# First-layer blocks taken ahead: four 32-column matmuls in place of one of the full array

**Profile.** One profiled execution on the slowest core, in us unless ns is written; L12 is line 12 of the kernel. 1 busy time (PEld: TensorE's weight loads), 2 busy tenths in 40 slices (PEclk: granted clock), 3 DMA queues, 4 the chain that ended last, 5 costly groups with the idle time before them and its releaser, 6 DMA issues.

```text
span 186.7 us, 3359 instructions
## 1 busy us (share of the span) xinstructions
PE 173.4 (93%) x1336; PEld 50.3 (27%) x1337; DVE 161.1 (86%) x226; ACT 79.8 (43%) x121; POOL 96.2 (52%) x102
## 2 busy tenths in 40 slices
PE   7696999899999999999989999899998999997994
PEld 2242444222222222222212222222121222221462
DVE  1786999699999999999999999999999999994200
ACT  4449799326743591223133462213214553116211
POOL 4788777777777777877777787772000000000000
PEclk9889999999999999999999999999999999999999
DMA  5999999110000000110000100110000000000000
GB/s 152 350 395 406 409 405 383 39 17 14 13 14 16 14 14 11 14 18 11 14 14 14 14 14 11 18 14 9 0 4 0 0 0 4 0 0 0 0 4 0
DMA packets 8376, 13.19 MB, mean 71 GB/s; under 512 B 2573, under 2 KB 6033, under 8 KB 7977
## 3 DMA queue, kind: packets, MB, share of 16 engines
q1 hardware_dynamic: 5136, 11.29, 15.9%
q0 software_dynamic: 3072, 1.58, 5.2%
q10 hardware_dynamic: 152, 0.11, 0.2%
HBM read 12.97 MB, written 0.00 MB: 69 GB/s over the span
## 4 chain that ended last, share of the span: by engine, by line
DVE 46%; PE 40%; DMA 5%; ACT 3%; issue 3%; SPq 1%; ACTq 0%
DVE prod L623 29%; PE y_ps L730 11%; DVE prod L627 10%; PE y_ps L688 9%; PE z_ps L742 8%; PE y_ps L760 5%; DMA scratch<-in_small 5%; DVE scratch L640 5%; PE y_ps L783 2%; PE y_ps L819 2%; PE y_ps L815 2%; DVE emb_t L609 2%; PE z_ps L688 1%; ACT scratch L493 1%; ACT y_ps L573 1%
## 5 line engine op out<-in xcount | busy, mean ns | idle before, releaser
L460 POOL DMA_INDIRECT gathered<-in_table,rows_sb x96 | 95.0, 990 | 29.2 <-issue 29.0
L623 DVE TENSOR_TENSOR prod<-y_ps,emb_t 128x1024 f32<-128x1024 f32 (+1 forms) x107 | 91.0, 893 | 2.7 <-PE y_ps L730 2.6
L730 PE MATMUL y_ps<-emb_t,m_sb 32*128 32x512 f32 x400 | 57.0, 639 | 4.7 <-DVE prod L623 3.7
L529 ACT COPY y_copy<-y_ps 128x512 f32<-128x512 f32 x50 | 29.3, 587 | 73.7 <-PE y_ps L730 73.6
L742 PE MATMUL z_ps<-prod,sel_z_sb 128*32 128x512 f32 x400 | 53.1, 604 | 0.0
L627 DVE TENSOR_TENSOR prod<-y_copy,emb_t 128x512 f32<-128x512 f32 x50 | 33.9, 679 | 0.0
L688 PE MATMUL y_ps<-onehot,scratch 128*32 128x512 bf16 x374 | 25.0, 399 | 3.4 <-DVE onehot L603 3.4
L730 PEld LDWEIGHTS y_ps<-emb_t,m_sb 32*128 32x128 f32 x400 | 15.9, 183 | 44.9 <-issue 30.0
L603 DVE TENSOR_SCALAR onehot<-scratch,row_of_sb 128x2048 bf16<-128x2048 int16 (+1 forms) x36 | 24.2, 735 | 3.9 <-ACT scratch L493 2.1
L760 PE MATMUL y_ps<-z_sb,w_sb 128*128 128x512 f32 x48 | 27.0, 645 | 0.0
L519 ACT COPY emb_t<-emb_t 32x512 f32<-32x512 f32 (+1 forms) x30 | 18.5, 616 | 1.4 <-DVE emb_t L609 0.8
(11 more groups left out here) (40 smaller groups left out, 50.9 us busy)
## 6 DMA issues: line engine op xcount, KB each, us to landing
prod<-in_ids_rows SPq DMA_DIRECT2D x3, 1024.0 KB, 9.1
m_sb<-in_m_in SPq DMA_DIRECT2D x6, 512.0 KB, 9.1
w_sb<-in_w SPq DMA_DIRECT2D x1, 1792.0 KB
gathered<-in_table,rows_sb POOLq DMA_INDIRECT x96, 2.4
scratch<-in_small SPq DMA_DIRECT2D x2, 640.0 KB, 7.4
scratch<-in_small SPq DMA_DIRECT2D x2, 512.0 KB, 6.4
w_sb<-in_w SPq DMA_DIRECT2D x1, 512.0 KB
m_sb<-in_m_in SPq DMA_DIRECT2D x1, 128.0 KB, 10.7
```

The source lines that it names most:

```text
L460: pool.indirect_dma_start(out=gathered[:, g, u, :], out_offset=None, in_=table[:, :], in_offset=bass.IndirectOffsetOnAxis(ap=rows_sb[:, GA ...
L529: nc.scalar.copy(y_copy[:, m % COPY_SLOTS, :], y_ps[:, bank(m, COPIED), :]).then_inc(y_copied, 1)
L623: nc.vector.tensor_tensor(prod[:, m % PROD_SLOTS, t:t + n, :], y_ps[:, bank(m, t):bank(m, t) + n, :], emb, ALU.mult).then_inc(prod_ready, 1)
L730: mm = nc.tensor.matmul(y_ps[:, bank(m, t), :], m_sb[DIM * t:DIM * t + DIM, m, :], emb_t[DIM * t:DIM * t + DIM, x // CH, :], start=True, s ...
```

**Old kernel.**

- time, median of 3 runs: 188.63 us (188.6 to 189.96)
- time of the profiled execution: 188.51 us
- its span: 186.7 us
- TensorE matmuls busy: 173.4 us (93%)
- VectorE busy: 161.1 us (86%)
- ScalarE busy: 79.8 us (43%)
- chain that ended last: VectorE 46%, TensorE 40%, DMA 5%, ScalarE 3%
- first-layer blocks (L760), matmuls: 48 in the trace for 24 in the program, 27.0 us busy
- sums (L742), matmuls: 400 in the trace for 200 in the program, 53.1 us busy

**Reference program.**

```python
e = jnp.stack([tbl_0[ids[:, 0]], ..., tbl_39[ids[:, 39]]], axis=1)    # 512 x 40 x 32
iidx, jidx = jnp.triu_indices(40, k=1)                                # 780 pairs
z = jnp.einsum('bpd,pde,bpe->bp', e[:, iidx, :], bilinear_matrices, e[:, jidx, :])
h = jnp.concatenate([z, dense_ctx], axis=1)                           # 512 x 796
h = jnp.maximum(h @ W_top1 + b_top1, 0.0)                             # 796 -> 512
h = jnp.maximum(h @ W_top2 + b_top2, 0.0)                             # 512 -> 256
y = h @ W_top3                                                        # 256 -> 1
```

**Modification.** Each block of 128 hidden units is computed by four matmuls with 32 columns of the weights each. Each writes its 32 partitions of the same PSUM bank, in the column tiles that the sums use. What is waited for, the order of the steps and who reads the bank are the same.

```diff
-                mm = nc.tensor.matmul(y_ps[:, bank("ahead", r, n), :], w1_sb[:, zc, P * n:P * n + P], z_sb[:, zc, :],
-                                      start=(zc == ROUNDS[r][0]), stop=(zc == ROUNDS[r][-1]))
+
+                for q in range(CH):
+                    at = P * n + DIM * q
+                    mm = nc.tensor.matmul(y_ps[DIM * q:DIM * q + DIM, bank("ahead", r, n), :], w1_sb[:, zc, at:at + DIM],
+                                          z_sb[:, zc, :], start=(zc == ROUNDS[r][0]), stop=(zc == ROUNDS[r][-1]))
                 if zc == ROUNDS[r][-1]:
                     mm.then_inc(ahead_ready, 1)
```

**Predicted.** TensorE and VectorE were taken as almost equally loaded, VectorE setting the end for most of the time. Up to 0.80 plus up to 0.10 us gave at most 0.90; 0.6 off 188.5 gave 187.9 us, range 187.1 to 189.0.

**After the run.** The edit saved 1.2% of the run time.

The changed kernel takes 186.99 us (median of 6 runs, 186.73 to 187.27). The kernel before took 189.94 us beside it (6 runs, 188.60 to 190.18); the ratio is 0.988 with a 95% interval of 0.984 to 0.991. Timed a second time, the ratio is 0.995 (0.992 to 0.998). The ratios leave out executions more than 1.5% above the fastest of the same kernel: none in the first comparison, four of the kernel before in the second. The changed kernel is faster. That the two ratios differ I put down to the look-ups at the start, which the change leaves as they are and which take 12.0 us in some profiles and 13.5 us in others. Four of the first six runs of the kernel before stood at 189.9 to 190.2 us, where two of the profiled executions with the longer look-ups stand (189.95 and 190.16 us, of two kernels of the experiments); the kernel before itself was not profiled with them.

The account below looks back on a forecast made before the run.

Parts of the forecast that it names:

- The saving of a block: First-layer block behind a sum group: 1.05 us falls to 0.85 us, 0.20 us less, over 24 blocks 4.8 us of TensorE time.
- most of TensorE's saving would turn into waiting for VectorE: Most of the 4.8 us becomes TensorE idle time, because it then waits for VectorE to free banks.
- at most 0.9 us on the end: What can reach the end is VectorE's idle time, from 46 to 60 and 145 to 168 us: at most 0.90 us.
- The first stretch: From 46 to 60 us, TensorE full, VectorE idle for 1.19 us: four blocks give up to 0.80 us.
- The stretch from 145 to 168 us up to 0.10: Near the end, VectorE is idle for 0.10 us only, so up to 0.10 us can reach the end.
- a chance of 0.08: Whole kernel: the chance given to a result faster by over 1%.
- 0.85: Whole kernel: the chance given to a time within 1% of the kernel before.
- The rival: All 24 blocks: no overlap, 1.25 us each, 4.8 us on top, about 190.2 us; no own chance, slower by over 1% 0.07.

**Why the prediction was half right.**

The gain has one main cause: a block in four 32-column pieces has the tiling of the sum group in front of it, and costs TensorE 0.19 to 0.20 us less. Six of the 24 blocks lie where TensorE sets the pace in the changed kernel, and these give the 1.2 us that the kernel gained. The saving of a block was forecast in size and reason (1.05 us down to 0.85 us, the cost of a second sum group behind a first) and measured as 1.06 down to 0.86 us. I call what is saved the changeover between two tilings, and three measurements of the traces support it. Two sum groups back to back take 1.92 us where one takes 1.06, so a group without a changeover costs 0.86 us. The full-array float32 matmuls of the first layer's last four blocks, two for each block, start 0.43 us apart once they follow each other (their weight loads, L786, at 172.32 and 172.75 us in the timeline of the changed kernel further down), so that a full block without a changeover also costs 0.86 us: the full array is not slower in itself. And with all blocks as two pieces of 64 columns, sum and block took 2.00 us, against 2.05 us with the full array and 1.86 us with 32 columns. The Trainium skill, page "TensorEngine Tiling (Array Packing)", section "Key Properties", says that changing the tiling mode, not just the tile, drains TensorE; the 0.14 us between 2.00 and 1.86 us agree, with 64 and 32 columns as two modes. What the array does in that time no run shows, nor was the number of pieces varied apart from their width.

That most of TensorE's saving would turn into waiting for VectorE was right. The prediction put 4.8 us on TensorE and at most 0.9 us on the end; with only the sixteen middle blocks in pieces the length from the point where TensorE takes over from VectorE to the end stayed as it was (144.77 us before, 144.79 us then), and TensorE was merely idle for longer.

The first stretch, 46 to 60 us, was also right: its four blocks of 0.20 us were allowed up to 0.80 us. Three of them lie on the chain of waits, and with only the first chunk's blocks in pieces that length fell by 0.62 us, to 144.15 us.

The step that failed is the end. "The stretch from 145 to 168 us up to 0.10" was read off VectorE's idle time, and it was 0.6 us: with only the last four blocks in pieces the length fell by 0.57 us, to 144.20 us. The chain of waits of the kernel before has TensorE's lines almost without a break from 141.58 to 167.77 us, with six blocks on it; the prediction did not use it. Nor would it have given the answer alone: 6 x 0.20 = 1.2 us is too much, because at the first three of these blocks VectorE is close behind and holds the chain of the changed kernel, up to 156.03 us. Two things were wrong in the prediction's reading. The smaller is that VectorE's idle time was too low. Its records overlap, 0.68 us long at steps of 0.60 us, so that a gap of up to 0.08 us does not show; by starts, VectorE gains 0.25 us here (its last pair of multiplications starts 1.42 us earlier, its addition near 139 us 1.17 us). The larger is that the end waits for TensorE's queue and not for VectorE's last products. Timeline of the kernel before:

```profile
167.79 1.82 DVE L623 TENSOR_TENSOR prod<-y_ps,emb_t 128x512 f32<-128x512 f32 x2
...
169.74 0.81 PE L776 MATMUL y_ps<-warm_sb 128*128 128x512 bf16 x3 [0.16 <-DVE prod L623]
169.99 2.14 ACT L573 COPY y_ps<-scratch 128x512 f32<-128x512 f32 x4 [1.61 <-remote]
...
170.48 1.06 PE L742 MATMUL z_ps<-prod,sel_z_sb 128*32 128x512 f32 x8
...
172.07 0.57 ACT L533 COPY z_sb<-z_ps 128x512 f32<-128x512 f32 x1
```

and of the changed kernel:

```profile
166.37 1.81 DVE L623 TENSOR_TENSOR prod<-y_ps,emb_t 128x512 f32<-128x512 f32 x2
...
167.96 0.81 PE L779 MATMUL y_ps<-warm_sb 128*128 128x512 bf16 x3 [0.16 <-issue]
...
168.84 1.07 PE L742 MATMUL z_ps<-prod,sel_z_sb 128*32 128x512 f32 x8
...
170.30 0.57 ACT L533 COPY z_sb<-z_ps 128x512 f32<-128x512 f32 x1
...
172.32 0.19 PEld L786 LDWEIGHTS y_ps<-z_sb,w_sb 128*128 128x128 f32 x1 [0.24 <-issue]
...
172.75 0.19 PEld L786 LDWEIGHTS y_ps<-z_sb,w_sb 128*128 128x128 f32 x1 [0.24 <-issue]
```

TensorE opens the four PSUM banks of the first layer with a matmul of zeros each (L776, in the changed kernel L779), behind the last sums in its own queue; only then can ScalarE copy what was summed ahead into them, 2.14 us for four copies, and only behind those does it copy the last chunk of `z`. The last sum, which waits for VectorE's last product, ends at 171.54 us before and at 169.91 us after, 0.53 and 0.39 us ahead of the start of ScalarE's copy of `z` (L533). So VectorE's last products had time in hand. The profile of the kernel before does name VectorE as what released the opening (0.16 <-DVE prod L623), but the program waits there for no more than the first of these two multiplications, and in the changed kernel the opening starts at 167.96 us, before the two are over (166.37 + 1.81 = 168.18 us). The opening moved by 169.74 - 167.96 = 1.78 us with TensorE: the 0.55 us from ahead of the blocks, the 0.59 us of the first stretch, and 0.64 us behind it, of which 0.58 us are the last three blocks; VectorE's last multiplications moved by 1.42 us.

In sum 0.6 us were forecast and 1.25 us came. The time of 186.99 us lies 0.1 us below the range, which began at 187.1 us. The change alone would have left it inside: 188.51 us less 1.25 us is 187.3 us. So where the time fell was in part the luck of the start. The rest of the 2.95 us between the first two medians I put down to the start of the kernel, not to the change: of the 1.8 us between the two profiles, 0.55 us lie ahead of the first block, and twelve more runs gave a ratio of 0.995. By the first ratio, 0.988, the outcome is one that was given a chance of 0.08, by the second, 0.995, one that was given 0.85. The rival, quarters that do not overlap with the sum in front and cost 1.25 us a block, with 190.2 us, did not come about.

**What to carry to other kernels.**

Where small matmuls of one tiling alternate with full-array ones, the changeover is a cost of its own, here 0.14 to 0.20 us, and a block can be cut to the tiling of its neighbour to save one. What an engine's saving is worth is read stretch by stretch from whose line the chain of waits holds there, and from how close the next engine is behind: nine blocks lay on the chain of the kernel before, and six gave their 0.20 us. At a hand-over near the end, follow what the next stage really waits for, since it can be the emptied queue of one engine and not the last result of the busier one. When a start of the same instructions varies by more than the change, compare lengths from a common point behind it.

**What the runs showed that was not expected.**

The look-ups (L688) ahead of the pair products take 1.55 us longer in the profiles in which TensorE is granted the lower clock for a part of them. The kernel before, from its timeline of TensorE and its windows:

```profile
16.70 11.98 PE L688 MATMUL y_ps<-onehot,scratch 128*32 128x512 bf16 x198 [1.86 <-DVE onehot L603]
```

```profile
18.00:20.00 2.00, 2.00 (x44) 0.87 (x44) 2.00 (x4) 2.00 (x3) 1.70 (x2) 1.00 1.01 413
```

The kernel with only the first chunk's blocks in pieces, from the same views:

```profile
16.84 13.53 PE L688 MATMUL y_ps<-onehot,scratch 128*32 128x512 bf16 x198 [2.18 <-DVE onehot L603]
```

```profile
18.00:20.00 2.00, 2.00 (x28) 0.88 (x22) 1.46 (x3) 2.00 (x3) 1.53 (x2) 0.50 1.01 411
```

The instructions are the same, 198 look-up matmuls in the trace. In the second case the granted clock is 0.50 (1.2 instead of 2.4 GHz) from 18 to 20 us, shortly behind an idle time of 2.18 us, and 28 instead of 44 matmuls start in the two microseconds. In the three profiles with the fall (first chunk, middle chunks, 64 columns) TensorE had waited for 2.15 to 2.18 us; in three of the four others for 1.86, 1.36 and 1.85 us, and in the last, with only the last chunk's blocks in pieces, it did not stop at that point. The chain of waits leads from it over VectorE and ScalarE back to a DMA with a table's bytes, which lands at 11.95 us in the first of the two kernels above and at 12.09 us in the second. The 1.55 us are more than the whole change is worth. Runs of the kernel before stand near 188.5 and near 190.0 us, which fits it; others begin at 186.3 us, so the clock is not all that varies at the start. That the fall is caused by the longer wait was not tested by itself.
